# Ten sets of the MLP's gate and up inside the scan, and the last set ahead of the projection

## The chip, the cores and the metric

The kernel runs on all 8 cores of one Trainium2 chip (two dies of four cores). Four batch rows of 1024 tokens are shared out, two cores to a batch row. The metric is the device time of the slowest core in microseconds. Three runs of the kernel before gave 858.68 us as their median (857.64 to 860.06).

## The reference, cut to what matters

The input is (4, 1024, 512). Two layers follow each other with residuals. The first holds a Mamba block with a selective scan and, behind it, an MLP of width 1408. The second is a causal attention.

```python
# D_MODEL = D_INNER = 512, D_STATE = 32, DT_RANK = 128, D_FF = 1408
z, x, B, C, dt = split(rmsnorm(h0) @ in_proj.T)       # h0 = layernorm(input)
dt = softplus(dt @ dt_proj.T + b)
h  = exp(dt * A) * h + (dt * x) * B                   # the scan, 1024 steps
y  = sum(h * C) + x * D
h1 = h0 + (y * silu(z)) @ out_proj.T                  # "the projection"
xn = rmsnorm(h1)
out = h1 + (silu(xn @ gate.T) * (xn @ up.T)) @ down.T # the MLP
x = x + out
x = x + attention(layernorm(x))                       # 16 heads of 32, causal
```

## The kernel before, in words

A core works on 1024 tokens in two halves of 512 (`UP = 2`). The MLP's width of 1408 is `NF = 11` blocks of 128. A block's gate and up weights, with its rows of down, are a "set". There are 22 sets in all, 11 for each half of the tokens. Set n belongs to half n // 11. Each has two parts of work: gate and up (a product of 512 by 256 for 512 tokens), and "down n", its share of the sum behind them.

**The scan (`stage12`).** Each half has 128 tiles (`HALF_TILES`), numbered i from 0 in each half and w from 0 to 255 over both. A tile is a scan over 512 tokens on 128 lanes. For each tile TensorE spreads dt and dt times x over the lanes (`spread_dt`, line 1075, and `spread_dtx`, line 1094). ScalarE takes the exponential (line 749). VectorE multiplies with B (`spread_b`, line 885) and scans (line 902). GpSimd multiplies with C (line 544). For every fourth tile of the second half GpSimd does the multiplication with B as well (line 509), from a copy that ScalarE makes. Once in four tiles, where w % 4 is 1, TensorE gathers four products (`sum_group`, line 1102). The engines meet through semaphores. TensorE's dt ring has three banks and its dtx ring two, so it can be one or two tiles ahead of VectorE.

TensorE has time left in these tiles, and the kernel puts other work there. In the second half of the scan that is, for the first half's tokens, the projection, the norm behind it, and then gate and up of the first `HIDDEN = 9` sets. A set is eight "pieces" there, four of gate and four of up (line 1141). A piece is one float32 matmul of 128x128 by 128x512, which the chip runs as two instructions. The table `SETS_TILE` says which tile has which piece: from tile 28 on, three tiles of every four, never the tile of a gather. Two tiles behind the last gate piece of a set ScalarE takes the silu (two table loads around it, lines 692 to 698). Two tiles behind the last up piece VectorE multiplies (line 942), and ScalarE later rounds the result (line 706). Weights come by SyncE, two transfers for a set, in a program order that is mixed with the loads for the scan and the stores of y (`load_set`, line 456).

**Stage 3** does the rest of the MLP. Here float32 is made of three products of rounded parts: head times head, tail times head, head times tail (`products3`, lines 47 to 49). A set of gate and up is 24 matmuls, a down is 12. ScalarE makes each head (a rounded copy) and GpSimd the tail of a weight (line 1497), VectorE the tail of an activation. The program of TensorE goes over f = 0 to 10 twice. For the first half of the tokens the sets up to 8 have only their down left. In order: downs 0 to 7, set 9, the projection of the second half's tokens (48 matmuls, at `OUT_F = 9`), down 8, set 10, down 9, the turning of the normalised rows (`turn`, line 1712), down 10, and then set 11, the first of the second half. The projection waits for `y_tail_done`: VectorE must first have made the tails of the nine activations (line 1632), of the input (line 1638), and of the projection's own operands (lines 1504, 1513, 1508). Weights of stage 3 pass through a ring of three places (`RING`), the early downs through places of their own (`single`).

## Time and profile before

| | before |
|---|---|
| time of the profiled execution | 857.06 us |
| its span on the slowest core (core 2) | 855.3 us |
| median of three runs | 858.68 us |
| TensorE matmuls busy | 773.9 us, 90% of the span, 3342 instructions |
| VectorE busy | 705.4 us, 82% |
| GpSimd busy | 589.9 us, 69% |
| ScalarE busy | 450.1 us, 53% |

The busy shares are averages over stages with different limits. In the 40 slices of the page VectorE stands at 9 (90% or more) through nearly all of the first 25, the scan, and TensorE at 9 or 8 from there on. The clock that TensorE is granted (PEclk) is below 9 tenths in 12 of the first 17 slices, and at 9 (90% or more) in every slice behind them. Idle time of an engine that is not the limit costs nothing, so the views by stretch and the timelines say more than the totals.

### The profile page before, as it was taken

To read this page: it belongs to the slowest core of one execution; us is meant where nothing else is said; L and a number is where in the kernel's file an instruction comes from. 1 tells how busy PE (TensorE), PEld (TensorE's weight loads), DVE (VectorE), ACT (ScalarE), POOL (GpSimd) and SP (SyncE) were. 2 spreads that over 40 slices of the span, in tenths; PEclk is the share of its full clock that TensorE was granted. 3 is DMA by queue.
4 is the path that set the end of the run, shared out by engine and by line. 5 is a ranking of instruction groups with operands and counts; after the bars stand their busy time and mean duration, and the time that the engine had idled before them with its cause. 6 is when DMAs were issued, how large, how long until landed. Compare 5 with 4: busy or idle time off the path is not lost. (4 is left out here: it accounts for less than half of the span.)

```text
span 855.3 us, 10316 instructions; the slowest of 8 cores (844.4 to 855.3 us)
## 1 busy us (share of the span) xinstructions
PE 773.9 (90%) x3342; PEld 412.0 (48%) x3342; DVE 705.4 (82%) x906; ACT 450.1 (53%) x749; POOL 589.9 (69%) x478
## 2 busy tenths in 40 slices
PE   3799889989988987989899898999999999999998
PEld 2544334434432223223232323878877787655555
DVE  5799999999999898799999999956883662756765
ACT  4565475766566546656666665443353321354462
POOL 3079879989989988788889897624445390265363
PEclk9879878969875697799999999999999999999999
DMA  8233653455257381071160405534741399256001
GB/s 244 67 87 92 155 137 75 146 121 119 94 136 196 99 183 51 0 161 49 50 135 25 148 1 156 180 118 109 223 126 38 99 245 254 58 106 177 3 2 50
DMA packets 70773, 96.51 MB, mean 113 GB/s; under 512 B 7232, under 2 KB 30016, under 8 KB 70720
## 3 DMA queue, kind: packets, MB, share of 16 engines
q1 hardware_dynamic: 70720, 95.86, 42.1%
q8 instruction: 26, 0.43, 0.2%
q14 instruction: 27, 0.22, 0.1%
HBM read 67.20 MB, written 24.90 MB: 108 GB/s over the span
## 5 line engine op out<-in xcount | busy, mean ns | idle before, releaser
L544 POOL TENSOR_TENSOR s_hc<-s_h,s_C_in 128x512 f32<-128x512 f32 x256 | 325.1, 1291 | 62.4 <-DVE s_h L902 55.0
L749 ACT ACTIVATE s_dt_ps<-s_dt_ps,s_negA 128x512 f32<-128x512 f32 x256 | 167.1, 660 | 123.0 <-PE s_dt_ps L1075 118.6
L902 DVE TENSOR_TENSOR_SCAN s_h<-s_dt_ps,s_carry,s_dtxB 128x512 f32<-128x512 f32 x128 | 161.2, 1272 | 4.7 <-issue 2.8
L885 DVE TENSOR_TENSOR s_dtxB<-four_banks,s_B_in 128x512 f32<-128x512 f32 x224 | 150.3, 671 | 17.2 <-PE four_banks L1094 12.2
L1075 PE MATMUL s_dt_ps<-s_both_in,s_spread 64*128 64x512 f32 x252 | 140.0, 560 | 19.0 <-DVE s_h L902 19.0
L902 DVE TENSOR_TENSOR_SCAN s_h<-s_dt_ps,s_dtxB 128x512 f32<-128x512 f32 x128 | 155.3, 1214 | 0.6 <-DVE s_dtxB L885 0.6
L1094 PE MATMUL four_banks<-s_both_in,s_spread 64*128 64x512 f32 x252 | 128.2, 539 | 26.9 <-DVE s_dtxB L885 26.4
L1094 PEld LDWEIGHTS four_banks<-s_both_in,s_spread 64*128 64x128 f32 x252 | 48.6, 208 | 153.0 <-DVE s_dtxB L885 78.4
L1497 POOL TENSOR_TENSOR s_w_tail<-s_raw,s_w_head 128x512 fp32r<-128x512 f32 x39 | 57.2, 1496 | 64.7 <-ACT s_w_head L1384 64.7
L1075 PEld LDWEIGHTS s_dt_ps<-s_both_in,s_spread 64*128 64x128 f32 x252 | 51.7, 206 | 70.1 <-DVE s_h L902 64.3
L1141 PE MATMUL four_banks<-s_u,s_softplus 128*128 128x512 f32 x144 | 83.1, 660 | 0.8 <-ACT s_u L689 0.8
L1102 PE MATMUL s_y_ps<-s_hc,s_gather 128*32 128x512 f32 x512 | 81.7, 715 | 1.5 <-POOL s_hc L544 1.5
L2067 POOL TENSOR_TENSOR s_row_sum<-s_row_sum,s_prob 128x384 f32<-128x384 f32 (+1 forms) x48 | 51.7, 1113 | 38.3 <-PE s_o_ps L2339 30.2
L2183 DVE TENSOR_REDUCE s_mx<-s_o_ps 128x1 f32<-128x512 f32 (+1 forms) x80 | 45.3, 596 | 36.3 <-PE s_o_ps L2301 32.7
L509 POOL TENSOR_TENSOR s_dtxB<-s_x_repeated,s_B_in 128x512 f32<-128x512 f32 x32 | 40.6, 1269 | 24.7 <-PE s_y_ps L1102 18.0
L47 PE MATMUL four_banks<-x_head,in_w_head 128*128 128x512 f32 x88 | 45.4, 516 | 3.9 <-DVE x_tail L841 3.1
L47 PE MATMUL s_gu_ps<-x_head,s_w_head 128*128 128x512 f32 x104 | 41.0, 394 | 2.4 <-POOL s_w_tail L1497 2.2
L2320 PE MATMUL s_e_ps<-s_q_stack,s_k_stack 98*128 98x512 f32 (+3 forms) x128 | 41.4, 387 | 0.4 <-DMA s_q_stack<-s_nm_t 0.4
L49 PE MATMUL s_gu_ps<-x_head,s_w_tail 128*128 128x512 f32 x104 | 40.5, 389 | 0.0
L48 PE MATMUL s_gu_ps<-x_tail,s_w_head 128*128 128x512 f32 x104 | 40.5, 389 | 0.0
L2120 ACT ACTIVATE s_prob<-s_e_ps 128x384 f32<-128x384 f32 (+1 forms) x48 | 23.2, 528 | 30.3 <-PE s_e_ps L2322 28.3
L2053 POOL MEMSET s_k_stack<- 2x4096 f32 x4 | 14.1, 3514 | 36.4 <-PE s_o_ps L49 36.3
(370 smaller groups left out, 1489.7 us busy)
## 6 DMA issues: line engine op xcount, KB each, us to landing
both_s<-s_parts SPq DMA_DIRECT2D x28, 256.0 KB, 3.1
s_both_in<-both_s SPq DMA_DIRECT2D x28, 256.0 KB, 6.2
s_C_in<-C_s SPq DMA_DIRECT2D x28, 256.0 KB, 7.8
s_k_stack<-k_s SPq DMA_DIRECT2D x24, 256.0 KB, 6.2
k_s<-s_kq_out SPq DMA_DIRECT2D x8, 512.0 KB, 4.5
s_raw<-gate_w SPq DMA_DIRECT2D x13, 256.0 KB, 3.2
s_raw<-up_w SPq DMA_DIRECT2D x13, 256.0 KB, 3.6
s_raw<-down_w SPq DMA_DIRECT2D x13, 256.0 KB, 4.3
```

The costliest lines, as they stand in the source:

```text
L47: nc.tensor.matmul(out, w_head, x_head, start=first, stop=False)
L544: nc.gpsimd.tensor_tensor(hc[:, w % 8], h[:, w % 8], C_in[:, it % 2, v % 4], ALU.mult).then_inc(multiplied, 1)
L749: nc.scalar.activation(decay(w), decay(w), ACT.Exp, scale=negA[:, i:i + 1]).then_inc(exp_done, 1)
L885: nc.vector.tensor_tensor(dtxB[:, w % BRING], dtx_ps[:, POSITION[w] % 2], B_in[:, it % 2], ALU.mult).then_inc(b_done, 1)
L902: nc.vector.tensor_tensor_scan(h[:, w % 8], decay(w), dtxB[:, w % BRING], start, ALU.mult, ALU.add).then_inc(scanned, 1)
L1075: nc.tensor.matmul(decay(w), spread[0:64, q], both_in[0:64, u, r, :], start=True, stop=True).then_inc(dt_ready, 1)
L1094: nc.tensor.matmul(dtx_ps[:, n % 2], spread[64:P, q], both_in[64:P, u, r, :], start=True, stop=True).then_inc(dtx_ready, 1)
L1102: last = nc.tensor.matmul(y_ps[STATE * r:STATE * (r + 1), :], gather[:, q], hc[:, (GROUP * g + r) % 8], start=q == 0, stop=q == TILES // G ...
L1141: last = nc.tensor.matmul(o_ps[:, bank, :], weights_c, u2[:, c, :], start=c == 0, stop=c == NC - 1)
L1497: last = nc.gpsimd.tensor_tensor(tail, source, head.bitcast(F32), ALU.subtract)
L2067: nc.gpsimd.tensor_tensor(acc, acc, prob[:, k % 2, hh, 0:width(blk)], ALU.add).then_inc(added, 1)
L2183: nc.vector.reduce_max(mx[:, hh, slot, part:part + 1], score_bank(it, n)[:, 0:keys], axis=AX_X).then_inc(ring_free, 1)
```

## The change

The number of sets whose gate and up are made in the scan becomes ten (`HIDDEN = 10`). For that the pieces take seven tiles of every eight, from tile 28 on: only tiles with i % 8 equal to 1 are left out, so half of the tiles with a gather now have a piece too. There are 80 pieces and not 72, and the last stands at tile 118, before at 123. Set 9 has only its down in stage 3, whose weights are one more single place (`raw_9`, over `both_in`, loaded late in the scan); the weights of the projection come in three transfers into other places. Set 10 is the one set that the first half's tokens have left in stage 3, and it stands ahead of the projection (`OUT_F = 10`). Down 8, which stood at f = 9, now follows the projection together with down 9.

```diff
-HIDDEN = 9
+HIDDEN = 10
+OUT_PAIR_HOME = 225248
...
-    SETS_TILE = dict(zip((i for i in range(SETS_AT, HALF_TILES) if i % GROUP != 1),
+    SETS_TILE = dict(zip((i for i in range(SETS_AT, HALF_TILES) if i % (2 * GROUP) != 1),
                          itertools.product(range(HIDDEN), range(2), range(NC))))
...
+        persist["home"]["both_in"] = -(-nc.sbuf_base // 32) * 32
         both_in = sb("both_in", [P, 2, REP, TT], F32R)
...
-        out_halves = [persist["at"](f"s1_out_w_half{n}", [P, 2, DM], persist["home"]["upper"] + 4 * (NC * FF * n + HIDDEN * TT))
-                      for n in range(2)]
...
+        raw_9 = persist["at"]("s1_down_raw_9", [P, DM], persist["home"]["both_in"])
+        out_rows = [persist["at"](f"s1_out_w_row{n}", [P, DM], persist["home"]["upper"] + 4 * (NC * FF * n + HIDDEN * TT))
+                    for n in range(2)]
+        out_pair = persist["at"]("s1_out_w_pair", [P, 2, DM], OUT_PAIR_HOME)
...
                 for i in range(2):
                     sp.wait_ge(multiplied, TILES_ALL - 8 + 3 * (i + 1))
-                    cols = slice(P * (HIDDEN + i), P * (HIDDEN + i + 1))
+                    if i == 0:
+                        sp.dma_start(raw_9[:, :], d["down_w"][start:start + P, :]).then_inc(next_loaded, 16)
+                    cols = slice(P * ((HIDDEN + i) % NF), P * ((HIDDEN + i) % NF + 1))
...
-    OUT_F = 9
+    OUT_F = NF - 1
...
                 def split_single(n):
-                    act.wait_ge(next_loaded, 64)
+                    act.wait_ge(next_loaded, 96)
...
                     dve.wait_ge(x_loaded[1], 16)
+                    dve.wait_ge(w_ready, split_count(HIDDEN - 1))
...
                         if t + 1 < UP and f == OUT_F:
                             for s in range(NS):
                                 project(s)
-                        if f:
+                            down(n - 2)
+                        if f and n != OUT_F - 1:
                             down(n - 1)
```

Three places show what moves. The line numbers of the changed kernel are 1 to 8 higher.

**TensorE, in the second half of the scan, around a gather in a tile with i % 8 equal to 5.** The first two rows are the two spreads (dtx and dt), the third is the gather, and rows with `s_u` and `s_softplus` are pieces of gate or up. Before:

```order
L1094 MATMUL four_banks<-s_both_in,s_spread 128x512
L1075 MATMUL s_dt_ps<-s_both_in,s_spread 128x512
L1102 MATMUL s_y_ps<-s_hc,s_gather 32x512 x4
L1075 MATMUL s_dt_ps<-s_both_in,s_spread 128x512
L1141 MATMUL four_banks<-s_u_65,s_softplus 128x512
L1094 MATMUL four_banks<-s_both_in,s_spread 128x512 x2
```

Now:

```order
L1101 MATMUL four_banks<-s_both_in,s_spread 128x512
L1082 MATMUL s_dt_ps<-s_both_in,s_spread 128x512
L1109 MATMUL s_y_ps<-s_hc,s_gather 32x512 x4
L1148 MATMUL four_banks<-s_u_65,s_softplus 128x512
L1082 MATMUL s_dt_ps<-s_both_in,s_spread 128x512
L1148 MATMUL four_banks<-s_u_65,s_softplus 128x512
L1101 MATMUL four_banks<-s_both_in,s_spread 128x512 x2
```

One more piece stands directly behind the gather, ahead of the next tile's spread of dt.

**VectorE, at the start of stage 3.** `in_w_tail` is the tail of an activation of the MLP (nine, now ten), `x_tail` that of the input, and `s_y` by `s_z` is the gating of y ahead of the projection. Before:

```order
L1632 TENSOR_TENSOR in_w_tail<-s_gu,in_w_head 128x512
L1634 TENSOR_TENSOR down_tail<-s_x_rows,down_head 128x512
L1632 TENSOR_TENSOR in_w_tail<-s_gu,in_w_head 128x512 x5
L1638 TENSOR_TENSOR x_tail<-s_u_65,x_head 128x512 x4
L1504 TENSOR_TENSOR s_y<-s_y,s_z 128x512 x4
L1513 TENSOR_TENSOR q_tail<-s_out_w_half_68,q_head 128x512 x2
```

Now:

```order
L1640 TENSOR_TENSOR in_w_tail<-s_gu,in_w_head 128x512
L1642 TENSOR_TENSOR down_tail<-s_x_rows,down_head 128x512
L1640 TENSOR_TENSOR in_w_tail<-s_gu,in_w_head 128x512 x6
L1646 TENSOR_TENSOR x_tail<-s_u_65,x_head 128x512 x4
L1511 TENSOR_TENSOR s_y<-s_y,s_z 128x512 x4
```

The row of five tails has become a row of six, ahead of everything that the projection needs.

**TensorE, behind the projection in stage 3.** Rows with `down_head` or `down_tail` are a down, rows with `s_gu_ps` and `x_head` are gate and up, and the rows with `ident` turn the normalised rows. Before, the end of down 8 and the start of set 10:

```order
L47 MATMUL four_banks<-down_head,in_w_head 128x512
L48 MATMUL four_banks<-down_tail,in_w_head 128x512
L49 MATMUL four_banks<-down_head,in_w_tail 128x512
L47 MATMUL s_gu_ps<-x_head,s_w_head 128x512
L48 MATMUL s_gu_ps<-x_tail,s_w_head 128x512
L49 MATMUL s_gu_ps<-x_head,s_w_tail 128x512
```

Now, the end of down 9, the turning, and the start of down 10:

```order
L49 MATMUL four_banks<-down_tail,in_w_head 128x512
L50 MATMUL four_banks<-down_head,in_w_tail 128x512
L1720 MATMUL s_row_ps<-ident,v_all 128x128 x8
L1720 MATMUL s_gu_ps<-ident,v_all 128x128 x8
L48 MATMUL four_banks<-s_w_head,in_w_head 128x512
L49 MATMUL four_banks<-s_w_tail,in_w_head 128x512
```

Set 10 no longer stands between the projection and the turning: what is left there are downs 8 and 9, 24 matmuls, where there were 48.

## Rows read from the trace of the kernel before

**Rows 1.** Span and mean granted TensorE clock, slowest core.
```profile
core 2: 855.3 us, clock 0.918
```

**Rows 2.** Stretches of core 2: busy us, instructions, granted clock (PEclk).
```profile
330.00:370.00 40.00, 35.55 (x108) 13.11 (x108) 32.68 (x37) 24.12 (x38) 30.06 (x25) 0.74 0.05 13
...
450.00:500.00 50.00, 46.22 (x159) 15.26 (x159) 48.88 (x55) 32.63 (x48) 44.91 (x37) 1.00 0.23 75
```

**Rows 3.** VectorE groups, 370 to 600 us: busy, mean ns, idle before.
```profile
L902 DVE TENSOR_TENSOR_SCAN s_h<-s_dt_ps,s_carry,s_dtxB 128x512 f32<-128x512 f32 x88 | 110.7, 1272 | 3.6 <-issue 2.1 <-DVE s_dtxB L885 1.6
...
L885 DVE TENSOR_TENSOR s_dtxB<-four_banks,s_B_in 128x512 f32<-128x512 f32 x65 | 43.4, 667 | 0.0
...
L942 DVE TENSOR_TENSOR s_gu<-s_softplus,four_banks 128x512 f32<-128x512 f32 x9 | 6.0, 662 | 0.0
```

**Rows 4.** Timeline of TensorE, four tiles: start us, us, instructions.
```profile
465.98 0.50 PE L1094 MATMUL four_banks<-s_both_in,s_spread 64*128 64x512 f32 x1 [0.20 <-DVE s_dtxB L885]
...
466.41 1.13 PE L1141 MATMUL four_banks<-s_u,s_softplus 128*128 128x512 f32 x2
467.46 0.49 PE L1094 MATMUL four_banks<-s_both_in,s_spread 64*128 64x512 f32 x1
...
468.94 0.50 PE L1075 MATMUL s_dt_ps<-s_both_in,s_spread 64*128 64x512 f32 x1
...
470.43 0.50 PE L1094 MATMUL four_banks<-s_both_in,s_spread 64*128 64x512 f32 x1
...
471.13 1.13 PE L1141 MATMUL four_banks<-s_u,s_softplus 128*128 128x512 f32 x2
472.47 0.49 PE L1094 MATMUL four_banks<-s_both_in,s_spread 64*128 64x512 f32 x1 [0.21 <-DVE s_dtxB L885]
```

**Rows 5.** Timelines of ScalarE and VectorE in the same four tiles.
```profile
468.70 1.28 ACT L692 ACT_TABLE_LOAD   x1
...
472.66 1.28 DVE L902 TENSOR_TENSOR_SCAN s_h<-s_dt_ps,s_carry,s_dtxB 128x512 f32<-128x512 f32 x1 [0.25 <-issue]
```

**Rows 6.** Timeline of TensorE, two pieces at the end of the slow stretch.
```profile
349.92 2.07 PE L1141 MATMUL four_banks<-s_u,s_softplus 128*128 128x512 f32 x2
...
353.07 1.35 PE L1141 MATMUL four_banks<-s_u,s_softplus 128*128 128x512 f32 x2
```

**Rows 7.** TensorE in stage 3: line 47's first start, then its timeline.
```profile
L47 PE MATMUL s_gu_ps<-x_head,s_w_head x104: 389/389/499, 546.7 to 668.4; 128*128 128x512 f32 x104
...
552.19 0.50 PE L47 MATMUL s_row_ps<-q_head,v_head 128*128 128x512 f32 x1
...
558.73 0.50 PE L47 MATMUL s_row_ps<-q_head,v_head 128*128 128x512 f32 x1 [0.81 <-DVE v_all L1534]
...
575.22 1.03 PE L1712 MATMUL s_row_ps<-ident,v_all 128*128 128x128 f32 x8
...
580.06 0.47 PE L47 MATMUL s_gu_ps<-x_head,s_w_head 128*128 128x512 f32 x1 [0.20 <-issue]
```

**Rows 8.** Timeline of VectorE in stage 3.
```profile
532.82 8.58 DVE L1632 TENSOR_TENSOR in_w_tail<-s_gu,in_w_head 128x512 fp32r<-128x512 f32 x5
...
549.65 2.49 DVE L1508 TENSOR_TENSOR v_tail<-s_y,v_head 128x512 fp32r<-128x512 f32 x4
...
568.49 2.75 DVE L1546 SCALAR_TENSOR_TENSOR v_all<-v_all,s_rstd,s_norm 128x512 f32<-128x512 f32 x4
...
578.68 1.28 DVE L1552 TENSOR_TENSOR x_tail<-s_gu_ps,x_head 128x512 fp32r<-128x512 f32 x2
```

**Rows 9.** Timelines of ScalarE and GpSimd in stage 3.
```profile
531.29 0.63 ACT L1377 ACTIVATE down_head<-s_down_raw 128x512 fp32r<-128x512 f32 x1 [0.74 <-PE four_banks L49]
...
537.40 5.16 POOL L1497 TENSOR_TENSOR s_w_tail<-s_raw,s_w_head 128x512 fp32r<-128x512 f32 x3
```

**Rows 10.** SyncE: the issue of set 5's up weights, and line 456's landing.
```profile
423.21 0.57 SPq L456 DMA_DIRECT2D s_softplus<-up_w  x1
...
DMA to landing us min/median/max: 2.9/4.1/5.5
```

More of the change, by code:

```diff
@@ L210, in stage12 @@
         raw_678 = persist["at"]("s1_down_raw_678", [P, 3, DM], persist["home"]["dt_raw"])
-        out_halves = [persist["at"](f"s1_out_w_half{n}", [P, 2, DM], persist["home"]["upper"] + 4 * (NC * FF * n + HIDDEN * TT))
-                      for n in range(2)]
-        persist["raw_singles"] = [raw_45[:, n, :] for n in range(2)] + [raw_678[:, n, :] for n in range(3)]
-        persist["out_raw"] = [out_halves[c // 2][:, c % 2, :] for c in range(NC)]
+        raw_9 = persist["at"]("s1_down_raw_9", [P, DM], persist["home"]["both_in"])
+        out_rows = [persist["at"](f"s1_out_w_row{n}", [P, DM], persist["home"]["upper"] + 4 * (NC * FF * n + HIDDEN * TT))
+                    for n in range(2)]
+        out_pair = persist["at"]("s1_out_w_pair", [P, 2, DM], OUT_PAIR_HOME)
+        persist["raw_singles"] = [raw_45[:, n, :] for n in range(2)] + [raw_678[:, n, :] for n in range(3)] + [raw_9[:, :]]
+        persist["out_raw"] = [row[:, :] for row in out_rows] + [out_pair[:, n, :] for n in range(2)]
         set_raw = [work[:, 2 * n:2 * n + 2, :].rearrange("p a t -> p (a t)") for n in range(2)]
@@ L485, in _ @@
                 for n in range(2):
-                    sp.dma_start(out_halves[n][:, :, :], d["out_w"].rearrange("(c p) m -> p c m", p=P)[:, 2 * n:2 * n + 2, :]).then_inc(next_loaded, 16)
+                    sp.dma_start(out_rows[n][:, :], d["out_w"][P * n:P * (n + 1), :]).then_inc(next_loaded, 16)
+                sp.dma_start(out_pair[:, :, :], d["out_w"].rearrange("(c p) m -> p c m", p=P)[:, 2:4, :]).then_inc(next_loaded, 16)
                 store_y(6)
```

## The prediction

> **What bounds the kernel now.** I read the spans by core first, then the busy times of stretches, then who waits for whom in the two stages that the change touches, and last the timelines there, engine by engine.
>
> The slowest core is core 2, with a span of 855.3 us [rows 1]. The profiled execution took 857.06 us, so 1.8 us lie around the span, and it is 1.6 us below the median of 858.68 us. My sum is made on this trace, and the difference is then taken from the median.
>
> In the second half of the scan VectorE is the bound: 48.88 of 50 us busy from 450 to 500, at a full clock of TensorE (1.00, the level of 2.4 GHz) [rows 2]. A scan takes 1272 ns and a multiplication with B 667 ns [rows 3]; overlapped ends taken off, that is 1.19 and 0.59 us, and the multiplication falls away in every fourth tile. So four tiles cost VectorE 4 x 1.19 + 3 x 0.59 = 6.53 us. TensorE is close behind. Four tiles there take 1.48 us (spreads and piece), 1.48 (spreads and gather), 1.49 (spread and piece) and 1.75 (three spreads and a piece: 0.70 to the piece's start, and 1.05 for it), together 6.20 us [rows 4]; then it waits for VectorE. A piece costs 467.46 - 466.41 = 1.05 us.
>
> In stage 3 TensorE is the bound. From 558.73 to the turning at 575.22 it issues 24 + 12 + 24 + 12 = 72 matmuls in 16.49 us, 0.229 us each with no gap, and set 9 took 552.19 - 546.7 = 5.49 us for 24 [rows 7].
>
> **What goes in stage 3.** 24 matmuls, 5.49 us, all on the path. Their removal brings three waits near it.
>
> First, the projection. VectorE's tails end at 549.65 + 2.49 = 552.14 us, and the projection starts at 552.19, just as set 9 ends [rows 7, 8]. There is no slack. VectorE gets one more tail ahead of these. Its price is not that of a lone operation. The five tails of the row at 532.82 take 8.58 us, 1.72 each, beside GpSimd's weight tails (5.16 us for three, 1.72 each, to 542.56), while four of the same shape take 2.49 us, 0.62 each, later [rows 8, 9]. GpSimd gets one more weight tail too, so it works 1.72 us longer, and the new tail lies within that. I take 1.72 us, between 0.62 and 1.72. The projection then starts at 553.9, where TensorE is free at 552.2: a new wait of 1.7 us.
> The Trainium skill, SBUF — State Buffer, section "SBUF: two separate sides", says that VectorE operations with two SBUF inputs and GpSimd operations that read SBUF take a shared port in turns, for a whole instruction. By it one more operation on each side is dearer than it is alone, which speaks against this change; the two prices in the rows agree, and without the rule the wait would be 0.6 us.
>
> Second, inside the projection VectorE's chain (product, tail, layer norm, first residual) starts behind those tails as before. The third part of the projection waited 0.81 us at 558.73 [rows 7]. By the same chain it comes at 560.15 now, with a wait of 0.65. The projection ends 1.42 us later than before.
>
> Third, behind it. Only 24 matmuls (5.5 us) now stand ahead of the turning, which needs the normalised rows. The four of them took 568.49 to 571.24 [rows 8]; 1.42 later is 572.66 for the last, while TensorE arrives at 564.33 + 1.42 + 5.50 = 571.25 (564.33 is 558.73 + 24 x 0.229 and a latency of 0.1). So the turning ends near 573.05 and not at 572.3: 0.8 us of waiting. Then down 10 (2.75 us) ends at 575.8. Set 11 needs the input's tails, which ended at 579.96 and held it until 580.06 before [rows 7, 8]. The ScalarE work ahead of them no longer waits for down 9, since the place that it writes is free after down 6, so I put them at 574.5. Set 11 starts at 575.8, against 580.06: a gain of 4.3 us. The bounds are 5.9 (both new waits at nothing, and the old one of 0.4 gone) and 2.5 (the projection's wait twice as long).
>
> Set 10's weights must be ready at 546.7. GpSimd ends the first set at 537.40 + 5.16 = 542.56 [rows 9]; with one more single it is 544.3. The single's head waits on ScalarE for down 2. The last such head waited for a down already, and ran at 531.29 [rows 9]; 3 us later would still be in time for GpSimd at 537.4. No cost, with 2.4 us of cover. From set 11 on the ring of three places runs as it did.
>
> **What comes in the scan.** Set by set:
> - VectorE: a tenth product, 0.66 us (662 ns a piece), or 0.58 without the overlapped end [rows 3]. All on the path: +0.6.
> - ScalarE: a tenth silu between two table loads of 1.28 us. The exponentials queue behind it, and the scan at 472.66 stands 0.25 us behind the one at 468.70 [rows 5]. VectorE's scans lose 3.6 us in all over nine such sets [rows 3], 0.4 each: +0.4. The ninth one met the rounding of down weights at the end of the scan; the tenth, four tiles earlier, does not: -0.4.
> - TensorE: eight pieces, 8.4 us, in its idle time. This is what I am least sure of. Over eight tiles it now needs 2 x 6.20 + 1.05 = 13.45 us. VectorE needs 2 x 6.53 = 13.06, and with its share of a product (8 / 9.14 x 0.58 = 0.5) 13.6 on average, before its stalls. So the two engines are level. In a tile with gather and piece TensorE takes 2.5 us. It has some 0.9 us in hand before VectorE misses the next spread (that of 472.47 is done at 472.96, and VectorE comes for it behind the scan of 472.66, at 472.66 + 1.19 = 473.85 [rows 4, 5]), and wins back 0.2 to 0.3 us in each tile. Following eight tiles by these costs, the spread for the ninth comes 0.2 us late, unless a product or stall of VectorE falls in the later half of the eight. By the tables for silu and product that is so in nine of eleven such groups. I take 0.5 us; the bounds are 0 and 11 x 0.44 = 4.8 (0.4 being the whole difference of the two engines, lost every time).
> - The slow stretch. From 330 to 370 us core 2's TensorE has a granted clock of 0.74 on average, partly 1.2 GHz, and VectorE only 32.68 of 40 us of work [rows 2]. A piece there lasts 2.07 us [rows 6]. The new piece of tile 29 falls between 347 and 350, where TensorE is the bound. The clock comes back at 353 (the piece of 353.07 takes 1.35 us), so about half of its cost is lost behind it: +1.0, bounds 0 and 2.1.
> - SyncE: set 5's weights stand behind a store of y that VectorE releases in tile 70, and are needed at tile 74, not 82. The second transfer is issued at 423.21 and lands 2.9 to 5.5 us later [rows 10], at 426 to 429; four tiles of 1.7 us put TensorE's need at about 428. +0.2. The later loads have 3 us and more.
>
> The sum is 0.6 + 0.4 - 0.4 + 0.5 + 1.0 + 0.2 = +2.3 us in the scan and -4.3 us in stage 3: -2.0 us. 857.06 becomes 855.0, and the median of 858.68 becomes 856.6 us. The last piece stands at tile 118 and not 123, and the gather and the multiplications at the scan's end have no piece ahead of them, so I expect nothing from there. Behind set 11 everything is shifted as a whole.
>
> **The rivals.**
> - *The scan becomes bound by TensorE.* In each group of eight tiles the spread comes 0.44 us late, because TensorE (13.45 us) needs more than VectorE's bare 13.06 and the products fall where they don't help. Place: VectorE's multiplication with B in the tiles where i % 8 is 0. Price: 4.8 us in place of 0.5, so +6.6 in the scan, and +2.3 in all: 861.0 us, slower. It decides from a loss of 0.25 us a group (2.8 us), where the whole gain is gone. For it speaks that TensorE waited only 0.2 us in each four tiles [rows 4]; against it that VectorE has 0.1 to 0.2 us more to do on average.
> - *The scan hides it all.* TensorE's lag stays within its banks, and the slow stretch ends sooner with a denser TensorE. Then only the product's 0.6 us is left: -3.7 us, 855.0 us. For it speaks that VectorE's multiplications with B, the readers of the spreads, have 0.0 us of idle before them in this stretch [rows 3].
> - *The start of stage 3 gives less.* VectorE's chain ahead of the projection grows by more than one tail, since GpSimd's next set (line 1497) then lies beside it. With a gain of 2.5 us there the sum is -0.2: 858.5 us. Against it: in the row at 549.65 VectorE's tails took 0.62 us each.
>
> **How the numbers follow.** My forecast, a gain of 0.5 to 3.3 us, has 0.5; the scan that hides all 0.22; the TensorE-bound scan 0.15; the weaker start 0.13. I take 0.3% (2.6 us) as what a measurement of this kernel tells from no change. The forecast gives 0.2 to faster and 0.3 to same, the second case 0.22 to faster, the third 0.1 to slower and 0.05 to same, the last 0.1 to same and 0.03 to slower: 0.42 faster, 0.45 same, 0.13 slower. The forecast's own range is 855.4 to 858.2 us. With the others until 2 in 10 are left out it is 853.9 to 860.2 us.
>
> **What the profile would show.** Stage 3: TensorE waits 1 to 2 us ahead of the projection for VectorE's tail of y, 0.5 to 1 us at the turning, and from the start of VectorE's row of tails to set 11 it is 43 us, not 580.06 - 532.82 = 47.2. VectorE's row of six tails takes 10.3 us. The scan: ten products, about ten short idles of VectorE of 0.2 to 0.5 us, and a scan of the second half that is 2.3 us longer. I am wrong if VectorE's idle ahead of the multiplications with B is named as waiting for the spreads for more than 3 us in all, or if the projection's wait is over 3 us.

## The result, and the profile after

The changed kernel is slower. Its median over 6 runs is 867.3 us (865.48 to 870.51), against 859.5 us for the kernel before over 6 runs beside it (857.64 to 861.66): a ratio of 1.0109, with a 95% interval of 1.0085 to 1.0133. The forecast was 856.6 us with a range to 860.2. Ratios here leave out runs in which one half of the chip was disturbed; the medians of the experiments further down are over all their runs. The trace below is of a run of 870.51 us. Its line numbers are 7 higher than before in the scan (L902 is L909, the pieces of L1141 are L1148) and 8 higher in much of stage 3.

Spans of two cores that matter below (us from the first to the last instruction, and mean granted clock of TensorE), against [rows 1]:

```profile
core 1: 853.9 us, clock 0.917
...
core 3: 868.8 us, clock 0.898
```

**Where the time is, by core.** I took the start of every scan of VectorE from its timeline, so the second half can be measured in blocks of eight tiles, on all eight cores. Means over the eight cores, in us, good to 0.1:

```
                          before   after   difference
start, to tile 28          342.9   343.8     +0.9
tiles 28 to 127            173.9   184.0    +10.1
last scan to first gu       25.1    27.0     +1.9
first gu to the turning     28.5    24.7     -3.8
turning to the end         279.1   280.2     +1.1
span                       849.4   859.7    +10.3
```

"First gu" is the first gate matmul of stage 3. The same for the tiles, in blocks (the mean of all cores; then cores 1 and 3 of the changed kernel):

```
tiles    28-36 36-44 44-52 52-60 60-68 68-76 76-84 84-92 92-100 100-108 108-116 116-124 124-127
before    15.1  14.2  14.2  13.4  13.9  14.2  14.2  13.4  13.9   14.2    14.2    13.9    4.7
after     17.4  15.6  13.6  14.0  14.2  16.2  17.7  14.6  14.3   14.6    13.6    14.0    4.1
  core 1  17.6  15.6  13.6  14.0  14.2  14.2  16.2  13.8  14.4   14.6    13.6    14.0    4.1
  core 3  16.1  15.6  13.6  14.0  14.2  18.3  19.6  15.4  14.3   14.6    13.6    14.0    4.1
```

So stage 3 gave nearly what it should, and the scan lost five times what was forecast: in tiles 28 to 44, in tiles 68 to 92, and behind the last scan. Most other blocks are within 0.6 us of before. Loss at a few places is not what an engine that is too busy everywhere would show.

**The clock in those tiles.** Stretches of core 3 and then of core 1 of the changed kernel (us, busy us and instructions of PE, PEld, DVE, ACT, POOL, then the granted clock, DMA share, GB/s), against [rows 2]:

```profile
430.00:440.00 10.00, 10.00 (x23) 2.57 (x21) 5.80 (x7) 3.02 (x5) 2.90 (x3) 0.57 1.00 225
...
450.00:500.00 50.00, 47.71 (x155) 14.99 (x157) 45.95 (x52) 31.29 (x46) 40.53 (x33) 0.94 0.31 84
```

```profile
430.00:440.00 10.00, 8.94 (x35) 2.54 (x34) 7.55 (x9) 6.29 (x9) 8.41 (x7) 1.00 0.94 182
...
450.00:500.00 50.00, 47.53 (x163) 15.14 (x163) 48.34 (x54) 32.50 (x47) 43.24 (x36) 1.00 0.23 75
```

On core 3 TensorE is busy for all of 430 to 440, at a clock of 0.57, mostly its lower level of 1.2 GHz, while VectorE works 5.8 of 10 us. Core 1 does the same work at 1.00. Before, all eight cores were at 1.00 from 360 us to the end of the scan.

**What VectorE waited for.** Its groups on core 3 from 370 to 600 us, against [rows 3]:

```profile
L909 DVE TENSOR_TENSOR_SCAN s_h<-s_dt_ps,s_carry,s_dtxB 128x512 f32<-128x512 f32 x87 | 109.1, 1272 | 6.2 <-issue 3.2 <-ACT s_dt_ps L756 2.3 <-DVE s_dtxB L892 0.7
L892 DVE TENSOR_TENSOR s_dtxB<-four_banks,s_B_in 128x512 f32<-128x512 f32 x64 | 42.9, 671 | 8.0 <-PE four_banks L1101 8.0
...
L949 DVE TENSOR_TENSOR s_gu<-s_softplus,four_banks 128x512 f32<-128x512 f32 x9 | 6.0, 664 | 0.0
```

The durations are unchanged. New are 8.0 us ahead of the multiplication with B, for TensorE's spreads (0.0 before), and one wait of 2.3 us for ScalarE's exponential. Each has a first cause. The 8.0 us aren't the price of the denser pieces by themselves. Core 1 has the same pieces in the same tiles, and its row over the same stretch is:

```profile
L892 DVE TENSOR_TENSOR s_dtxB<-four_banks,s_B_in 128x512 f32<-128x512 f32 x63 | 42.1, 668 | 0.1
```

**Cause A: ScalarE at tiles 33 and 79.** ScalarE of core 3 around the silu of set 5 (start us, us, instruction):

```profile
442.54 0.60 ACT L768 ACTIVATE s_x_repeated<-four_banks 128x512 f32<-128x512 f32 x1 [1.06 <-PE four_banks L1101]
443.15 1.28 ACT L699 ACT_TABLE_LOAD   x1
444.45 0.60 ACT L703 ACTIVATE s_softplus<-four_banks 128x512 f32<-128x512 f32 x1
445.06 1.28 ACT L705 ACT_TABLE_LOAD   x1
446.36 1.82 ACT L756 ACTIVATE s_dt_ps<-s_dt_ps,s_negA 128x512 f32<-128x512 f32 x3
```

and VectorE's scan behind it:

```profile
447.11 1.28 DVE L909 TENSOR_TENSOR_SCAN s_h<-s_dt_ps,s_carry,s_dtxB 128x512 f32<-128x512 f32 x1 [2.34 <-ACT s_dt_ps L756]
```

In tiles with i % 4 = 3 ScalarE copies a spread for GpSimd, and that copy waited 1.06 us for TensorE. The two table loads and the silu, 3.2 us, stand right behind it, and three exponentials queue behind them. VectorE stood still for 2.34 us. All eight cores have this wait. No silu of the kernel before stood in such a tile; the new spacing of sets moved one there. At tile 33 the rounding of u's last part stands between the second table load and the next exponential (0.63 us), and VectorE waited 2.0 us. Before, that silu came a tile later, behind all such roundings, and the wait behind it was 0.7 to 0.8 us.

**Cause B: set 5's weights.** SyncE on core 3, and the landing of its weight loads, against [rows 10]:

```profile
422.08 0.57 SPq L460 DMA_DIRECT2D s_softplus<-up_w  x1
...
DMA to landing us min/median/max: 2.9/5.1/9.7
```

and TensorE, rows with pieces only:

```profile
429.25 2.08 PE L1148 MATMUL four_banks<-s_u,s_softplus 128*128 128x512 f32 x2 [2.77 <-DMA s_softplus<-up_w]
...
432.40 2.08 PE L1148 MATMUL four_banks<-s_u,s_softplus 128*128 128x512 f32 x2
...
435.13 2.07 PE L1148 MATMUL four_banks<-s_u,s_softplus 128*128 128x512 f32 x2
...
439.22 1.13 PE L1148 MATMUL four_banks<-s_u,s_softplus 128*128 128x512 f32 x2
```

TensorE came at 426.48 and waited 2.77 us, until 7.2 us after the issue. Behind the wait three pieces took 2.08 us each, nearly twice the 1.13 us of one at 439.22. So the wait is paid twice: once as a wait, and again as ten microseconds at half clock. The wait was 3.2, 3.1, 2.8, 2.6 and 2.5 us on cores 0, 2, 3, 4 and 5, 0.3 on core 6, and absent on cores 1 and 7. Cores 1, 6 and 7 are the ones with 14.2 us in tiles 68 to 76, as before; the five others took 16.6 to 18.3.
The change didn't make the transfer slow. In the kernel before, the same transfer took 8.4 us on core 0, the longest of that line there, and 7.7 on core 6:

```profile
DMA to landing us min/median/max: 3.0/5.0/8.4
```

It did no harm, as TensorE came for it eight tiles later. [Rows 10] are of core 2, where it took 5.3. Why it takes 4 us on some cores and 8 on others stays open.
The Trainium skill, TensorE: Matmul & The Clock Gate, section "HAM oscillation — how this bites in real kernels", describes this pair: waits between bursts of matmuls make the clock gate fall, and the matmuls behind the wait cost double. The trace agrees, with 2.08 against 1.13 us for a piece, though the waits here (2.5 to 3.2 us) are mostly shorter than those of the page's example.

**Cause C: the last tiles.** Stretches of core 1, where A's and B's fallen clock is absent:

```profile
510.00:515.00 5.00, 2.52 (x13) 0.67 (x12) 5.00 (x7) 4.38 (x8) 4.64 (x5) 0.98 0.00 0
515.00:520.00 5.00, 4.57 (x17) 1.33 (x21) 5.00 (x6) 1.32 (x2) 3.07 (x3) 0.50 0.57 152
520.00:525.00 5.00, 5.00 (x17) 1.57 (x16) 3.62 (x5) 0.66 (x1) 5.00 (x5) 0.83 0.28 81
```

With no piece behind tile 118 TensorE is busy 2.52 of 5 us, and then its clock is 0.50. VectorE still runs full, so the tiles themselves lose nothing. But the gathers and half downs that end the scan run on the slow clock, and the first half down starts 0.5 us behind the last scan's start, where it was 2.0 us ahead of it before. Part of this isn't the clock: the last product now stands at tile 120 and not 125, so VectorE is through tiles 124 to 127 0.6 us sooner (4.1 us for 4.7) and its last scan starts earlier against the other engines. From tile 124 to the first gu the difference is 1.3 us (27.0 + 4.1 against 25.1 + 4.7).

**Stage 3.** TensorE of core 3 (first start of line 48, then its timeline), against [rows 7]:

```profile
L48 PE MATMUL s_gu_ps<-x_head,s_w_head x96: 389/389/501, 558.7 to 677.5; 128*128 128x512 f32 x96
...
565.80 0.50 PE L48 MATMUL s_row_ps<-q_head,v_head 128*128 128x512 f32 x1 [1.41 <-DVE v_tail L1515]
572.35 0.50 PE L48 MATMUL s_row_ps<-q_head,v_head 128*128 128x512 f32 x1 [0.81 <-DVE v_all L1542]
585.99 0.66 PE L1720 MATMUL s_gu_ps<-ident,v_all 128*128 128x128 f32 x4 [1.07 <-DVE v_all L1554]
589.22 0.39 PE L48 MATMUL s_gu_ps<-x_head,s_w_head 128*128 128x512 f32 x1
```

and VectorE, against [rows 8]:

```profile
544.71 10.30 DVE L1640 TENSOR_TENSOR in_w_tail<-s_gu,in_w_head 128x512 fp32r<-128x512 f32 x6
...
582.13 3.81 DVE L1554 SCALAR_TENSOR_TENSOR v_all<-v_all,s_rstd,s_norm 128x512 f32<-128x512 f32 x4
```

The row of six tails and the new wait ahead of the projection are as forecast. The four normalised rows took 3.81 us and not 2.75.

### The profile page after: what moved, and what is told of

It reads as the page before. It is cut to its first block and busy times, and to the rows that moved or that the text cites. A ratio compares the mean times of both kernels' runs of the same rounds, so it can differ in the third digit from the quotient of the medians.

```text
span 868.8 us, 10303 instructions; the slowest of 8 cores (850.2 to 868.8 us)
## 1 busy us (share of the span) xinstructions
PE 786.2 (90%) x3334; PEld 409.4 (47%) x3334; DVE 703.8 (81%) x906; ACT 452.1 (52%) x751; POOL 585.9 (67%) x476
## 5 line engine op out<-in xcount | busy, mean ns | idle before, releaser
L909 DVE TENSOR_TENSOR_SCAN s_h<-s_dt_ps,s_carry,s_dtxB 128x512 f32<-128x512 f32 x128 | 161.0, 1272 | 8.4 <-issue 5.2
L1082 PE MATMUL s_dt_ps<-s_both_in,s_spread 64*128 64x512 f32 x252 | 143.5, 573 | 17.6 <-DVE s_h L909 17.6
L909 DVE TENSOR_TENSOR_SCAN s_h<-s_dt_ps,s_dtxB 128x512 f32<-128x512 f32 x128 | 155.3, 1213 | 0.8 <-DVE s_dtxB L892 0.8
L1101 PE MATMUL four_banks<-s_both_in,s_spread 64*128 64x512 f32 x252 | 130.9, 552 | 21.0 <-DVE s_dtxB L892 20.5
L1148 PE MATMUL four_banks<-s_u,s_softplus 128*128 128x512 f32 x160 | 95.8, 682 | 3.7 <-DMA s_softplus<-up_w 2.8
L1504 POOL TENSOR_TENSOR s_w_tail<-s_raw,s_w_head 128x512 fp32r<-128x512 f32 x36 | 53.2, 1504 | 64.2 <-ACT s_w_head L1391 64.2
L1109 PE MATMUL s_y_ps<-s_hc,s_gather 128*32 128x512 f32 x512 | 86.9, 758 | 0.0
L2192 DVE TENSOR_REDUCE s_mx<-s_o_ps 128x1 f32<-128x512 f32 (+1 forms) x80 | 45.4, 596 | 40.6 <-PE s_o_ps L2310 37.0
L1148 PEld LDWEIGHTS four_banks<-s_u,s_softplus 128*128 128x128 f32 x160 | 25.2, 198 | 34.2 <-issue 31.1
L2307 PE MATMUL s_o_ps<-s_k_stack,s_q_stack 96*128 96x512 f32 (+1 forms) x80 | 34.3, 452 | 6.9 <-issue 5.1
L48 PE MATMUL s_gu_ps<-x_head,s_w_head 128*128 128x512 f32 x96 | 37.8, 394 | 2.2 <-POOL s_w_tail L1504 2.2
```

The costliest lines, as they stand in the source:

```text
L48: nc.tensor.matmul(out, w_head, x_head, start=first, stop=False)
L909: nc.vector.tensor_tensor_scan(h[:, w % 8], decay(w), dtxB[:, w % BRING], start, ALU.mult, ALU.add).then_inc(scanned, 1)
L1082: nc.tensor.matmul(decay(w), spread[0:64, q], both_in[0:64, u, r, :], start=True, stop=True).then_inc(dt_ready, 1)
L1101: nc.tensor.matmul(dtx_ps[:, n % 2], spread[64:P, q], both_in[64:P, u, r, :], start=True, stop=True).then_inc(dtx_ready, 1)
L1109: last = nc.tensor.matmul(y_ps[STATE * r:STATE * (r + 1), :], gather[:, q], hc[:, (GROUP * g + r) % 8], start=q == 0, stop=q == TILES // G ...
L1148: last = nc.tensor.matmul(o_ps[:, bank, :], weights_c, u2[:, c, :], start=c == 0, stop=c == NC - 1)
```

## The experiments

Three theories. **G** (gaps): the loss comes from three places at which TensorE is left without work, by A, B and C, and from the clock that falls behind them. **D** (density): TensorE, with pieces in seven tiles of eight, is the bound; this is my first rival. **S** (stage 3): the new order there costs it.

The runs came in three groups, each on one chip with the kernel before beside it: 865.4 us for the first group, 856.9 and 857.2 for the others. So only ratios and traces are compared across groups. All readings of tiles are means over the eight cores, made like the tables above.

### First group: mend A, mend B, mend both, density alone

`a_load5`, the changed kernel with:

```
-                store_y(5)
                 load_set(5)
+                store_y(5)
```

> The changed kernel with one edit: set 5's gate and up weights are transferred ahead of the store of y's fifth part and no longer behind it. Theory G (gaps): the changed kernel's second half of the scan is 8 to 18 us longer because TensorE is made to wait there (2.5 to 3.2 us for set 5's up weights on five cores, 2.0 us behind ScalarE at tile 79, and the empty last tiles), and because its granted clock falls behind each gap. Then the wait for up_w at about 429 us goes on all cores, the clock stays at 1.00 from 425 to 440 us, and the time is 3 to 5 us less than the changed kernel's 867.3: 862 to 864. Theory D (density): TensorE, given a piece in seven tiles of eight, is itself the bound, and the wait only takes the place of time that it would lose anyway: 0 to 1 us less, 866 to 867. Theory S (stage 3): the loss lies in the new order ahead of the projection: no change.

`a_silu`, with:

```
+    SILU_AT = {{33: 34, 79: 80}.get(i, i): n for i, n in SILU_AT.items()}
```

> The changed kernel with one edit: the silu of set 0 moves from tile 33 to 34 and that of set 5 from tile 79 to 80, both with their two table loads. Theory G: VectorE's idle of 2.3 us ahead of the scan behind tile 79 falls to 0.3 to 0.8 us on every core, the 2.0 us at tile 33 to 0.3 to 0.8, and TensorE's wait of 2.0 us behind them goes, with the stretch at half clock that follows on some cores: 3 to 5 us less than the changed kernel, 862 to 864. Theory D: TensorE is the bound, so VectorE's stalls are hidden behind it: 0 to 1 us less, 866 to 867. Theory S: no change.

`a_both`, with both edits:

> The changed kernel with both edits, the earlier transfer of set 5's weights and the silus of sets 0 and 5 one tile later. Theory G: the two gains add up, 6 to 9 us less than the changed kernel: 858 to 861, about the time before. What is left above my forecast of 856.6 is then the fallen clock in the last nine tiles, which have no piece. Theory D: 866 to 867, as without the edits. Theory S: no change, 867.

`b_dense`, the kernel before with:

```
-    ... if i % GROUP != 1),
+    ... if i % (2 * GROUP) != 1),
```

> The kernel before with one edit: nine sets as before, but their pieces stand in seven tiles of eight and not in three of four, so that the last piece comes at tile 109 and not at 123; stage 3 is untouched. Theory G: set 5's need comes at tile 74 and its silu at tile 79, as in the changed kernel, so the late transfer and the ScalarE stall are there too, and eighteen tiles at the end have no piece: 5 to 12 us more than before, 864 to 871. Theory D gives 3 to 6 us more by density alone: 862 to 865, with no wait named as the transfer's. Theory S: 859 to 860, as before.

Measured:

```
           median   ratio to before [95%]        tiles 28-127   28-44   68-92   last scan to first gu
before     865.4                                  173.9          29.3    41.8    25.1
after      (other chip) 1.0109 [1.0085, 1.0133]   184.0          33.0    48.5    27.0
a_load5    868.4    1.0015 [0.9976, 1.0054]       181.0          32.8    45.4    28.3
a_silu     866.0    1.0016 [0.9997, 1.0034]       177.9          30.4    44.9    28.0
a_both     863.4    0.9972 [0.9951, 0.9993]       176.3          30.6    43.0    27.9
b_dense    875.0    1.011, no interval            181.8          33.1    47.1    27.9
```

The tiles of before are those of its own trace on another chip. `b_dense` has no interval; its five runs lie between 873.4 and 879.0 us.

With both edits the kernel beats the one before, with the interval below 1. A costs 4.7 us of the scan (181.0 - 176.3), about half of it in tiles 28 to 44 (32.8 to 30.6) and half in 68 to 92 (45.4 to 43.0). VectorE's two stalls shrank from 2.0 and 2.3 us to 0.8 and 1.1, where G had said 0.3 to 0.8. B costs in the first comparison 1.6 (177.9 - 176.3), in the other 3.0 (184.0 - 181.0, across chips); it depends on how many cores have the late transfer, three of eight in `a_silu` and five in the changed kernel. The waits of VectorE and TensorE on one of these, core 4 of `a_silu` (line, releaser, us in total, times, longest):

```profile
DVE s_dtxB L892 <- PE four_banks L1101: 7.1, 4, 3.7
...
PE four_banks L1148 <- DMA s_softplus<-up_w: 3.9, 1, 3.9
```

A late transfer of 3.9 us becomes 7.1 us of VectorE waiting. In `a_both` no core has that wait, and core 3's clock holds:

```profile
430.00:440.00 10.00, 9.60 (x31) 3.15 (x30) 8.76 (x10) 7.53 (x11) 9.03 (x8) 1.00 0.65 115
440.00:450.00 10.00, 9.79 (x32) 2.86 (x30) 10.00 (x13) 5.74 (x9) 8.68 (x8) 1.00 0.14 43
450.00:500.00 50.00, 47.35 (x166) 15.08 (x168) 48.35 (x54) 33.02 (x49) 43.49 (x36) 1.00 0.24 74
```

TensorE is as dense here as in the changed kernel, so D, which said 866 to 867 for `a_both` as for the others, falls as the main cause, and S with it. `b_dense` shows the same from the other side. With nine sets and the old stage 3 it has 7.9 of the scan's 10.1 us of loss, since its silus of sets 0 and 5 and its need of set 5's weights fall in the same tiles. The size of the steps in total time is less sure than the tiles. Against the 1.0109 of the changed kernel each edit alone brought some 0.9%, twice what G had said, and both together 1.4%, where G had said 0.7 to 1.0. In microseconds `a_load5` missed G's 862 to 864 by 4, and the kernel before was itself at 865.4 on this chip. These ratios are across chips, and that of `a_load5` has a wide interval. On this chip stage 3 ran on a slower clock (last section), so that matmuls moved out of it are worth more; that part is argued and not shown.

### Second group: the end of the scan, density without gaps, and the price of A alone

`a_fill` is `a_both` with, behind the pieces in the same loop:

```
+                    elif max(HIDDEN_AT) < i < HALF_TILES and i % (2 * GROUP) != 1:
+                        pe.wait_ge(hidden, SET_STEPS * HIDDEN)
+                        nc.tensor.matmul(o_ps[:, 0, :], u2[:, 0, 0:P], u2[:, i % NC, :], start=True, stop=True)
```

> The changed kernel with both earlier edits (set 5's transfer earlier, two silus a tile later) and six further fp32 matmuls of a piece's shape, one each in tiles 121 to 127 but one, into a bank that nothing reads and that the first half down overwrites: added work, no result of it is used. Theory G: the granted clock fell to 0.50 in the scan's last tiles because they had no piece; with these it stays at 1.00 to about 525 us, the half downs come 1.5 to 3 us sooner, and the time is 1 to 3 us under the kernel with both edits (863.4 on its chip, 0.997 of before): a ratio of 0.994 to 0.996. Theory D: added work on the bounding engine, 6 us more of it: 2 to 6 us slower than with both edits. A third reading, that the fallen clock there is hidden behind VectorE: no change, 0.997.

`a_late` is `a_both` with:

```
-    ... if i % (2 * GROUP) != 1),
+    ... if i % (2 * GROUP if i < 92 else GROUP) != 1),
```

> The changed kernel with both earlier edits, and from tile 92 on the pieces again stand in three tiles of four and not in seven of eight: the last piece comes at tile 123, the last silu at 120 and the last product at 125, as before. Theory G: the clock holds to the end of the scan as it did before, with no work added, and the late product costs 0.4: ratio to before 0.993 to 0.996. Theory D: 5 of 11 dense groups are gone, and with them half of what density costs, so also a gain, 0.992 to 0.995; it is told apart by the run with added matmuls. If the clock at the end is hidden: 0.997.

`b_fill`: `b_dense` with the edits of `a_both` and `a_fill`:

> The kernel before (nine sets, stage 3 untouched) with dense pieces in seven tiles of eight, set 5's transfer earlier, the silus at tiles 33 and 79 a tile later, and further matmuls of a piece's shape in the tiles behind the last product (112 to 127 but two, 14 of them; nothing reads them). It has all that density brings and none of the three gaps. Theory G: the whole of the 9.7 us that density alone cost (875.0 against 865.4) is gone but for 0 to 1.5 us: ratio to before 0.999 to 1.003. Theory D: the 14 matmuls make it as dense to its end, so it loses 0.44 us a group, 4.8 us or more: 1.005 to 1.012.

`b_silu79` is the kernel before with:

```
+    SILU_AT = {{77: 79}.get(i, i): n for i, n in SILU_AT.items()}
```

> The kernel before with one edit: the silu of set 4, with its two table loads, stands in tile 79 (i % 4 is 3, as set 5's in the changed kernel) and not in 77. It prices the ScalarE stall by itself, with the old spacing of pieces. Theory G: VectorE's idle ahead of the scan behind it grows from 0.5 to about 2.3 us, TensorE waits 2 us, and the clock may fall behind that: 1.8 us more where it holds, up to 4 where it falls; ratio to before 1.002 to 1.005. Theory D, and a reading in which later slack takes such a stall in: 1.000 to 1.001.

Measured, against 856.9 us:

```
           median   ratio to before [95%]       tiles 28-127   last scan to first gu   first gu to turning
a_fill     858.7    1.0016 [0.9991, 1.0040]      176.9          27.4                    24.7
a_late     856.8    1.0004 [0.9978, 1.0030]      176.4          25.2                    24.7
b_fill     867.5    1.0113 [1.0048, 1.0178]      180.0          27.0                    28.5
b_silu79   861.9    1.0052 [1.0016, 1.0088]      177.7          25.1                    28.5
```

**C.** `a_late` has the stretch behind the last scan at 25.2 us on every core, as before, and core 3 keeps its clock:

```profile
510.00:515.00 5.00, 4.48 (x18) 1.30 (x16) 4.14 (x6) 4.96 (x9) 4.57 (x5) 1.00 0.00 0
515.00:520.00 5.00, 4.06 (x20) 1.27 (x23) 5.00 (x7) 3.40 (x7) 4.26 (x4) 1.00 0.32 91
```

So the 1.9 us behind the last scan are gone. That the clock alone made them is argued and not shown, as `a_late` puts the last silu and product back where they were before, too. And on the three cores of `a_fill` that kept their clock (below) the stretch still took 27.0 us, with the added matmuls standing ahead of the half downs. In total time `a_late` missed both theories: G had 0.993 to 0.996 and D 0.992 to 0.995, and it came out at 1.0004, no better than `a_both` with 0.9972 on the other chip, though its trace has the same in the tiles (176.4 and 176.3) and less behind the last scan. The two intervals just overlap, and the reason stays open.

**The added matmuls misled me.** By total time alone both runs lie in D's ranges and outside G's: `a_fill` is 0.4% slower than `a_both`, and `b_fill` has 1.0113. The traces say where. The added matmuls of `a_fill` begin at tile 122, with three tiles without a piece ahead of them, and that is too late on five of eight cores. The granted clock falls between 505 and 515 (core 1: 0.51, core 3: 0.63), and the added work is then done at half clock; a piece's shape on core 3, the first and the fourth of five rows:

```profile
511.15 2.01 PE L1153 MATMUL four_banks<-s_u 128*128 128x512 f32 x2
...
519.99 1.12 PE L1153 MATMUL four_banks<-s_u 128*128 128x512 f32 x2
```

Cores 0, 5 and 6 kept 1.00 and had 14.0 us in tiles 116 to 124, the five others 15.8 or 15.9. In `b_fill` the clock fell in the same way on all eight cores at the first added matmul, and tiles 108 to 116 took 17.2 us for 14.2 (14.3 on core 1, where it came back soonest). So these two runs don't tell what density costs at the end. They do show that the clock can fall behind two or three tiles without a piece, and that work which comes behind that makes the matter worse. Where the gaps are mended, from tile 44 to 108, `b_fill` took 113.8 us and the kernel before 111.6. That is 2.2 us for eight more pieces, one more silu and one more product, and I had 1.5 for these (0.6, 0.4 and 0.5). What lies above the 1.5 us is all that these tiles leave of D.

**A by itself.** `b_silu79` cost 1.0052, and its cores fall into two groups. Cores 4 and 5 had 15.4 and 13.9 us in tiles 76 to 84 and 84 to 92, the six others 16.7 and 15.7, against 14.2 and 13.4. All had the same stall of 1.6 us ahead of a scan. Stretches of core 4 and core 3 behind it:

```profile
435.00:440.00 5.00, 5.00 (x12) 1.71 (x11) 4.97 (x7) 2.35 (x4) 3.50 (x4) 0.66 0.00 0
440.00:445.00 5.00, 5.00 (x22) 1.55 (x21) 5.00 (x6) 2.69 (x5) 3.77 (x4) 1.00 0.00 0
```

```profile
440.00:445.00 5.00, 4.68 (x7) 1.68 (x8) 5.00 (x7) 1.51 (x4) 3.70 (x4) 0.55 0.09 25
445.00:455.00 10.00, 10.00 (x27) 2.83 (x26) 7.50 (x9) 4.53 (x8) 5.15 (x6) 0.72 0.00 0
```

Both fall, core 4 for some microseconds, core 3 for ten. The stall with the short fall is worth 1.7 us (29.3 - 27.6 in tiles 76 to 92), and with the long one 4.8 (32.4 - 27.6). One place of one silu moved the whole kernel by half a percent.

### Third group: the price of B alone, and a version without the gaps

`a_late81` is `a_late` with `79: 81` in place of `79: 80`:

> The kernel with both edits and the thinner pieces from tile 92 on, and the silu of set 5 at tile 81 and no longer at 80. With it at 80 the eight tiles 76 to 84 took 15.0 us on every core against 14.2 before. Theory G: the place of the silu is what costs there, so they take 14.2 to 14.4, and the kernel is 0.6 to 0.8 us faster than with it at 80: a ratio to before of 0.996 to 0.999. Theory D: the density of pieces costs there, and they stay at 15.0.

`a_best` is `a_both` with:

```
-    ... if i % (2 * GROUP) != 1),
+    ... if i % (2 * GROUP if 36 <= i < 100 else GROUP) != 1),
...
-    ... {33: 34, 79: 80} ...
+    ... {71: 73, 80: 81} ...
```

> Ten sets in stage 3's new order, set 5's transfer earlier, and the pieces in seven tiles of eight only from tile 36 to 99 (three of four ahead and behind, no piece in tile 29), silus of sets 4 and 5 at tiles 73 and 81. Theory G, with my forecast's +1.0 for the new piece in the slow stretch: tiles 28 to 44 cost what they did before (29.3 us, not 30.4), and the whole kernel is 1.5 to 3 us faster than before: ratio 0.996 to 0.998. Theory D: the same density in tiles 36 to 99, so no better than the kernel with the thinner pieces from tile 92 on: 1.000.

`b_wait5` is the kernel before with:

```
-                load_set(5)
                 load(7)
+                sp.wait_ge(multiplied, TILES_ALL - 49)
+                load_set(5)
```

> The kernel before with one edit: the load of set 5's weights is held until GpSimd has multiplied tile 78, so that it lands some 2 to 4 us after TensorE comes for it in tile 82. Nothing else of the spacing changes. Theory G: a wait of 2 to 4 us named up_w or gate_w on TensorE, behind it a granted clock of 0.50 for 5 to 8 us, and eight to sixteen tiles that take 3 to 7 us more on the cores where it falls: ratio 1.003 to 1.008. If a TensorE wait of this size is hidden by VectorE, as TensorE has idle time here: under 1 us, 1.000 to 1.001.

Measured, against 857.2 us:

```
           median   ratio to before [95%]       tiles 28-127   28-44   44-100   last scan to first gu
a_late81   856.3    1.0012 [0.9987, 1.0037]      176.6          30.7    98.7     25.1
a_best     854.9    0.9973 [0.9956, 0.9991]      175.5          29.2    99.0     25.1
b_wait5    859.0    1.0026 [1.0005, 1.0046]      175.9          28.8    99.8     25.1
before                                           173.9          29.3    97.4     25.1
```

**B by itself.** Every core of `b_wait5` waits, from 1.4 to 2.4 us; the clock falls on five. The whole kernel took 1.0026, where G had 1.003 to 1.008. TensorE of core 5, and of core 1, at the wait and behind it:

```profile
438.06 1.13 PE L1142 MATMUL four_banks<-s_u,s_softplus 128*128 128x512 f32 x2 [1.43 <-DMA s_softplus<-up_w]
439.77 1.12 PE L1142 MATMUL four_banks<-s_u,s_softplus 128*128 128x512 f32 x2
```

```profile
436.62 2.07 PE L1142 MATMUL four_banks<-s_u,s_softplus 128*128 128x512 f32 x2 [2.34 <-DMA s_softplus<-up_w]
439.78 2.07 PE L1142 MATMUL four_banks<-s_u,s_softplus 128*128 128x512 f32 x2
442.50 2.07 PE L1142 MATMUL four_banks<-s_u,s_softplus 128*128 128x512 f32 x2
```

Tiles 76 to 92 took 28.1 us on core 5 (+0.5) and 33.5 on core 1 (+5.9), for a wait that differs by 0.9 us. Length alone doesn't decide: core 3 waited 1.58 us, its clock fell, and it lost 3.9; core 0 waited 2.1, kept its clock, and lost 1.2. What does decide wasn't settled.

**The miss.** In `a_late81` tiles 76 to 84 stayed at 14.9 us, so the place of that silu isn't what costs there, as G had said, and the ratio of 1.0012 isn't G's 0.996 to 0.999. In `a_best`, with the same density, these tiles took 13.7, but 68 to 76 took 14.9. Over tiles 44 to 100 the two cost 1.3 and 1.6 us more than before, wherever silu and product stand: that is the price of the added set, density included.

**The version that beats both.** `a_best` is at 0.9973 of before, an interval of 0.9956 to 0.9991. Tiles 28 to 44 are back at 29.2 us with the piece of tile 29 gone, against 30.7 with it. VectorE of its core 3, from 370 to 600 us:

```profile
L909 DVE TENSOR_TENSOR_SCAN s_h<-s_dt_ps,s_carry,s_dtxB 128x512 f32<-128x512 f32 x84 | 105.7, 1270 | 4.4 <-issue 3.1 <-DVE s_dtxB L892 1.2
L892 DVE TENSOR_TENSOR s_dtxB<-four_banks,s_B_in 128x512 f32<-128x512 f32 x61 | 40.6, 665 | 0.2 <-issue 0.2
```

The wait for the spreads is gone (0.2 us, 8.0 in the changed kernel). The scan costs 1.6 us more than before and stage 3 gives 2.8 to 3.8 back, so 1.2 to 2.2 us should remain; the ratio says 2.3 us, with 0.8 to 3.8.

## Why the prediction was wrong, point by point

- **Stage 3, 4.3 us: right in its mechanism, a little too large.** The row of six tails took 10.30 us (forecast 10.3), the wait ahead of the projection 1.41 (1.7), the one inside it 0.81 (0.65), and the turning came 3.8 us sooner. From there I put the normalised rows at the 2.75 us of [rows 8]. They took 3.81 on core 3, beside GpSimd's tails of the next set (that these are the reason is argued), so the turning's wait was 1.07 us for its second half and set 11 started 44.5 us behind the row of tails, not 43. The gain at set 11's start is 2.8 us there (33.4 from [rows 7], 580.06 - 546.7, to 589.22 - 558.7 = 30.5), and over the cores, of which some have 1 us more and some not, 3.2 us.
- **Product, density and the slow stretch: right in their sum.** Only the slow stretch has a price of its own. With both gaps mended the scan costs 2.4 us more (176.3 - 173.9), where my terms add up to 2.3. The piece of tile 29 costs 1.1 us: tiles 28 to 36 take 13.8 or 15.4 us before (17.7 on core 2), by how long the clock lay low, and mostly 14.9 or 16.4 with the piece. Without it, in `a_best`, they are 13.8 and 15.4 again, or 16.1. So the first rival, TensorE as the bound, was rightly put low.
- **SyncE, +0.2: this step failed.** The need was right: TensorE came 4.4 us behind the issue, and I had 4.8. But I took the landing from core 2 alone, "2.9 to 5.5", as if it bounded this one on every core. It took 7.2 us on core 3. The trace that I had shows 8.4 and 7.7 us for this very transfer on cores 0 and 6, so the miss could have been seen beforehand. (The 9.7 us of the changed kernel is set 6's, at a DMA share of 1.00 from 430 to 440.) And I priced the lateness at itself, where it also lowers the clock. Over the cores B is 1.6 to 3.0 us in place of 0.2. On single cores it is far more: in tiles 68 to 92 core 0 of the changed kernel took 54.0 us and cores 1, 6 and 7, which had no such wait, 44.3.
- **The tenth silu, +0.4: this step failed.** I took the mean over nine sets as the price of a tenth. But the change moves every silu, and the price depends on what ScalarE has queued in that tile. What cost were two of the nine old silus in new tiles, not the tenth. All nine of before stood clear of the tiles with i % 4 = 3; the new table puts set 5's there. Its cost with that of tile 33 is 4.7 us.
- **"I expect nothing from there", of the scan's end: this step failed.** I looked at the queues, where a missing piece can only help, and not at the clock, which fell to 0.50 there. The stretch behind the last scan is 1.9 us longer, 1.3 if counted from tile 124, and how much of that the clock made stays open.
- **The range.** Its upper end was made from the two engines' work. That a piece takes 2.07 us after idle time stood in [rows 6], and the new schedule's gaps could have been tried against it. No rival had it. The sign that I gave, spreads waited for by more than 3 us, came out at 8.0 on core 3, but not for the reason that it stood for: on core 1, as dense, VectorE had 0.1 us of idle there. A slip besides: 858.68 less 2.0 is 856.7, not 856.6.

The sum of what the runs show, in means over cores: -3.2 in stage 3, +2.4 for the added set, +4.7 for A, +3.0 for B, +1.9 for C, together +8.8. The spans differ by 10.3, the medians by 7.8. Of the 1.5 us that are left of the spans 0.9 lie ahead of tile 28, where no piece stands, and the rest behind set 11; their causes are open. The slowest core of the profiled run has one thing more. Ahead of stage 5's first product TensorE of core 3 stands idle for 5.12 us. The program waits there for the transfers of k and q; the profile names no releaser:

```profile
733.40 0.55 PE L2307 MATMUL s_o_ps<-s_k_stack,s_q_stack 96*128 96x256 f32 x1 [5.12 <-issue]
```

Before, the longest such wait was 2.5 us. In other kernels here it was up to 4.1 us on some cores and absent on others, and I made no experiment on it.

## What to carry to other kernels

When instructions are packed more densely on an engine whose clock follows its work, price each new gap twice: the wait, and the matmuls behind it at half clock, which made a stall of 1.6 us into 4.8 and a late transfer of 2.3 into 5.9. If a spacing changes, walk every long group of another engine (here table load, silu, table load) through its new places, and every transfer through its new due time with the worst landing in reach, on all cores, and not with a mean or one core's. Spread filler work so that it ends with the stage: compressing it earned nothing here and left the end on a slow clock.

## What the runs showed of the hardware that I had not expected

- The clock fell behind two tiles (`b_fill`, all cores) or three (`a_fill`, five of eight) in which TensorE had only spreads and gathers, without any full stop, and pieces that came then took 2.0 us in place of 1.12 until it was back.
- Equal kernels on equal cores split in two: of eight cores with the same stall of 1.6 us, two had a low clock for a short time and six for ten microseconds. A mean over cores hides that, and the slowest core sets the time.
- The chip of the first group ran stage 3 at a third clock: 0.81 from 600 to 640 us on cores 0 to 3 of all four kernels traced there, 0.90 to 1.00 on cores 4 to 7. Core 3 of `a_both` and core 3 of `a_late` from 600 to 640 us:

```profile
600.00:640.00 40.00, 40.00 (x154) 33.31 (x153) 32.14 (x54) 18.31 (x24) 17.48 (x13) 0.81 0.49 135
```

```profile
600.00:640.00 40.00, 39.21 (x174) 32.14 (x173) 34.63 (x62) 19.40 (x25) 17.32 (x13) 1.00 0.53 156
```

  TensorE is busy nearly all the time in both, and the kernel before was 8 us slower on that chip (865.4 against 857). The Trainium skill, TensorE: Matmul & The Clock Gate, Part 1, names a limiter that takes a whole die to 13/16 of the clock when three of its cores run dense matmuls. The 0.81 of the one die agrees. That the other die stayed above it, and that the same stage had 1.00 on all eight cores of the other chips, does not.
